# Residual add and layer-norm sums of three chunks: from VectorE to TensorE and ScalarE

## What was changed

For the first three chunks (those that are finished inside the chunk loop), TensorE multiplies x by the identity into the PSUM bank and then adds the transposed y by four products with the identity, where it transposed y before. ScalarE copies the sum from PSUM to xt with a running sum per row, scales that to minus the mean, and squares the centred rows with a second running sum. GpSimd takes the variance from that sum, one step later in the loop (LAG + 2 instead of LAG + 1). VectorE has none of it any more in the loop; the last chunk keeps its code.

```diff
@@ VectorE
-            def post_add(c):
-                dve.wait_ge(s_y_turned, c + 1)
-                v.tensor_tensor(xt[:, TPC * c:TPC * (c + 1), :], xt[:, TPC * c:TPC * (c + 1), :],
-                                bank(TB).rearrange("p (j d) -> p j d", d=D), ALU.add).then_inc(s_y_added, 1)
-
-            def post_stats(c):
-                for j in range(TPC):
-                    v.bn_stats(stat2[:, j, :], xt[:, TPC * c + j, :]).then_inc(s_sums2, 1)
-
-            def post_var(c):
-                dve.wait_ge(s_sums2, TPC * c + TPC)
+            def last_var():
+                dve.wait_ge(s_sums2, TPC)
                 for j in range(TPC):
                     ins = v.bn_aggr(mv2[:, j, :], stat2[:, j, :])
                 ins.then_inc(s_x2, 1)
...
                     u_step(c, vv)
-                    if c and vv == LAG + 1:
-                        dve.wait_ge(s_y_added, c)
-                        post_stats(c - 1)
                     if vv > 1 or c:
                         scan_step(*((c, vv - 1) if vv else (c - 1, UPC - 1)))
-                    if c and vv == LAG:
-                        post_add(c - 1)
-                    if c and vv == LAG + 1:
-                        post_var(c - 1)
@@ ScalarE
                     act.wait_ge(s_summed, c * UPC + UPC)
                     if above_zero(c):
                         act.wait_ge(s_y_turned, c)
+                        act.wait_ge(s_x2, c)
                     a.activation(y2[:], bank(YB), ACT.Copy).then_inc(s_y, 1)
+                elif step == 0.3:
+
+                    act.wait_ge(s_y_turned, c + 1)
+                    for j in range(TPC):
+                        ins = a.activation(xt[:, TPC * c + j, :], psum[:, TB, j * P:(j + 1) * P], ACT.Copy,
+                                           accum_out=sm2[:, 1, j:j + 1])
+                    ins.then_inc(s_y_added, 1)
+                    act.wait_ge(s_y_added, c + 1)
+                    if above_zero(c):
+                        act.wait_ge(s_rstd2, c)
+                    ch.mark(a.activation(sm2[:, 3, :], sm2[:, 1, :], ACT.Copy, scale=-1.0 / D))
+                elif step == 0.6:
+                    ch.after()
+                    for j in range(TPC):
+                        ins = a.activation(y2[:, j * P:(j + 1) * P], xt[:, TPC * c + j, :], ACT.Square, bias=sm2[:, 3, j:j + 1],
+                                           accum_out=sm2[:, 2, j:j + 1])
+                    ins.then_inc(s_x2, 1)
...
                         if vv == LAG - 1:
                             post(c - 1, 0)
+                        elif vv == LAG:
+                            post(c - 1, 0.3)
+                        elif vv == LAG + 1:
+                            post(c - 1, 0.6)
@@ GpSimd
-                g.tensor_scalar(sm2[:, 0, :], mv2[:, :, 1], 1.0, EPS_LN, ALU.mult, ALU.add).then_inc(s_mean2, 1)
-                pool.wait_ge(s_mean2, 3 * c + 1)
+                last = c == NC - 1
+                var, per = (mv2[:, :, 1], 1.0) if last else (sm2[:, 2, :], 1.0 / D)
+                g.tensor_scalar(sm2[:, 0, :], var, per, EPS_LN, ALU.mult, ALU.add).then_inc(s_mean2, 1)
+                pool.wait_ge(s_mean2, 2 * c + 1)
                 g.tensor_tensor(sm2[:, 4, :], sm2[:, 0, :], minus_half[:].to_broadcast([P, TPC]), ALU.pow).then_inc(s_mean2, 1)
-                g.tensor_scalar(sm2[:, 3, :], mv2[:, :, 0], -1.0, 0.0, ALU.mult, ALU.add).then_inc(s_mean2, 1)
-                pool.wait_ge(s_mean2, 3 * c + 3)
+                if last:
+                    g.tensor_scalar(sm2[:, 3, :], mv2[:, :, 0], -1.0, 0.0, ALU.mult, ALU.add).then_inc(s_mean2, 1)
+                pool.wait_ge(s_mean2, 2 * c + 2 + last)
                 g.tensor_tensor(sm2[:, 5, :], sm2[:, 3, :], sm2[:, 4, :], ALU.mult).then_inc(s_rstd2, 1)
...
-                    if c and vv == LAG + 1:
+                    if c and vv == LAG + 2:
                         rstd2(c - 1)
@@ TensorE
                     pe.wait_ge(s_y, c + 1)
                     pe.wait_ge(s_c, min(c + 3, NC))
+                    mm(bank(TB), ident, xt[:, TPC * c:TPC * (c + 1), :].rearrange("p j d -> p (j d)"), start=True, stop=False)
                     for j in range(TPC):
-                        ins = t.transpose(psum[:, TB, j * P:(j + 1) * P], y2[:, j * P:(j + 1) * P], ident)
+                        ins = mm(psum[:, TB, j * P:(j + 1) * P], y2[:, j * P:(j + 1) * P], ident, start=False,
+                                 stop=(j == TPC - 1))
                     ins.then_inc(s_y_turned, 1)
```

More of the change, by code:

```diff
@@ L660, in _ @@
                 v.bn_stats(stat2[:, j, :], xt[:, NT - TPC + j, :]).then_inc(s_sums2, 1)
-            post_var(NC - 1)
+            last_var()
             shares(before)
-            dve.wait_ge(s_mean2, 3 * NC - 1)
+            dve.wait_ge(s_mean2, 2 * NC)
             dve.wait_ge(s_rows_stored, 16 * (NC - 1))
@@ L1057, in _ @@
             act.wait_ge(s_y_turned, NC - 1)
+            act.wait_ge(s_x2, NC - 1)
             for h in range(2):
```

## What the kernel has to compute

```python
# layer norm of x, then the selective scan; y is added to x
xs = layernorm(x)
delta = softplus(xs @ W_xproj[:64].T @ W_dt.T + b_dt);  B, C = ...
h = h * exp(delta * A) + xs * delta * B        # per token, 128 x 16 states
y = einsum('bdn,bn->bd', h, C) + xs * D
x = x + y                                      # the residual add
h2 = layernorm(x)                              # (x - mean) / sqrt(var + 1e-5)
# router, top-2 dispatch and expert network on h2; its result is added to x
```

## Baseline

| what | before |
|---|---|
| median of 3 runs | 286.29 us (286.29 to 286.51) |
| the profiled execution's own time | 287.6 us |
| its span in the profile | 285.8 us |
| mean granted TensorE clock | 0.936 |
| PE busy | 239.8 us, 84% |
| DVE busy | 232.2 us, 81% |
| POOL busy | 194.1 us, 68% |
| ACT busy | 126.3 us, 44% |
| chain that ended last: PE, DVE, issue, POOL | 41%, 29%, 12%, 9% |

### Profiler output for the unedited kernel

How to read it: one execution, slowest core, us unless ns; L and a number is a source line. 1 busy time by engine, 2 the same in 40 slices (tenths; PEclk the granted TensorE clock), 3 DMA queues, 4 the chain that set the end, 5 groups by cost and what they waited for, 6 DMA issues and landing times.

```text
span 285.8 us, 4443 instructions
## 1 busy us (share of the span) xinstructions
PE 239.8 (84%) x1467; PEld 165.1 (58%) x1467; DVE 232.2 (81%) x566; ACT 126.3 (44%) x270; POOL 194.1 (68%) x174
## 2 busy tenths in 40 slices
PE   6997979979996878797918988999999999999800
PEld 4642224315333323341715778899999999999700
DVE  3999999999999999998878877587878874555163
ACT  4585447727763655360220023364553736455300
POOL 2499998997799878897200477576777777744620
PEclk9999899987999999888977999999999999999965
DMA  7175380147014800110170022334242524310467
GB/s 208 52 175 195 73 213 8 33 111 224 2 22 105 243 0 0 37 37 0 39 256 2 22 55 48 87 119 141 65 156 57 160 72 145 88 37 22 136 256 268
DMA packets 23255, 28.37 MB, mean 99 GB/s; under 512 B 2816, under 2 KB 15296, under 8 KB 22848
## 3 DMA queue, kind: packets, MB, share of 16 engines
q1 hardware_dynamic: 20160, 22.64, 26.8%
q0 software_dynamic: 2560, 5.25, 6.8%
q10 hardware_dynamic: 512, 0.19, 0.3%
HBM read 14.97 MB, written 8.91 MB: 84 GB/s over the span
## 4 chain that ended last, share of the span: by engine, by line
PE 41%; DVE 29%; issue 12%; POOL 9%; DMA 4%; ACT 2%; SPq 0%; DVEq 0%; ACTq 0%; POOLq 0%
PE psum L1582 12%; DVE ring L561 10%; DVE ring L552 9%; PE psum L1561 6%; PE psum L1562 6%; PE psum L1563 6%; POOL ring L1224 4%; PE psum L1330 3%; DVE ring L778 2%; PE psum L1540 2%; POOL xn L1165 2%; PE psum L1396 2%; DMA wdt_s<-in_wdt 2%; DMA xn<-planes 1%; PE psum L1554 1%
## 5 line engine op out<-in xcount | busy, mean ns | idle before, releaser
L1224 POOL TENSOR_TENSOR ring<-ring,cbc 128x1024 f32<-128x1024 f32 x31 | 73.5, 2378 | 8.4 <-DVE ring L561 8.3
L561 DVE TENSOR_TENSOR_SCAN ring<-psum,ring 128x1024 f32<-128x1024 f32 x32 | 72.9, 2280 | 0.0
L1264 POOL DMA_INDIRECT ring<-rows,gid x40 | 38.4, 961 | 35.0 <-DVE gid L797 22.6
L982 ACT ACTIVATE psum<-psum,nega 128x510 f32<-128x510 f32 x64 | 39.5, 656 | 42.7 <-PE psum L1356 41.6
L1356 PE MATMUL psum<-stack,sel_r 128*128 128x512 f32 x116 | 47.2, 487 | 11.9 <-DVE ring L561 9.1
L1273 POOL DMA_INDIRECT planes<-ring,sid x40 | 40.3, 1008 | 19.3 <-issue 10.9
L840 DVE TENSOR_TENSOR ring<-psum,ring 128x320 f32<-128x320 f32 x64 | 31.4, 491 | 23.2 <-ACT ring L1099 18.4
L1356 PEld LDWEIGHTS psum<-stack,sel_r 128*128 128x128 f32 x116 | 20.1, 198 | 49.8 <-DVE ring L561 30.5
L1099 ACT ACTIVATE ring<-psum 128x320 f32<-128x320 f32 x64 | 28.1, 438 | 42.7 <-PE psum L1563 42.7
L1561 PE MATMUL psum<-parts,win_p 128*128 128x320 f32 x128 | 41.0, 320 | 2.0 <-DVE parts L816 2.0
L1396 PE MATMUL psum<-ring,cst 128*32 128x512 f32 x128 | 38.8, 665 | 3.2 <-POOL ring L1224 3.0
(11 more groups left out here) (174 smaller groups left out, 281.7 us busy)
## 6 DMA issues: line engine op xcount, KB each, us to landing
stack<-parts SPq DMA_DIRECT2D x16, 256.0 KB, 3.8
planes<-zero SPq DMA_DIRECT2D x3, 1024.0 KB, 6.8
win_s<-in_wg SPq DMA_DIRECT2D x8, 256.0 KB, 3.8
win_s<-in_w SPq DMA_DIRECT2D x8, 256.0 KB, 4.8
w_s<-in_w SPq DMA_DIRECT2D x8, 256.0 KB, 2.8
xt<-in_x SPq DMA_DIRECT2D x4, 256.0 KB, 4.5
out<-xt SPq DMA_DIRECT2D x4, 256.0 KB, 4.5
rows<-xn SPq DMA_DIRECT2D x4, 256.0 KB, 2.8
```

What stands on the lines that cost most here:

```text
L561: v.tensor_tensor_scan(hh[:, s].rearrange("p a b -> p (a b)"), decays(c, vv), uu[:, s].rearrange("p a b -> p (a b)"), 0.0, ALU.mult, ALU.a ...
L982: a.activation(at, at, ACT.Exp, scale=nega[:, g:g + 1]).then_inc(s_decay, 1)
L1224: g.tensor_tensor(hc[:, s], hh[:, s], cb, ALU.mult).then_inc(s_product, 1)
```

## Forecast, written ahead of the run

The prediction took VectorE to bound the kernel where the change acts; gains of about 1.3 us each in chunks 1 and 2 and 0.3 us in chunk 3 summed to 2.9 us, giving 283.4 us, range 281.6 to 286.3 us.

## Measured

Change in run time: +0.98%.

| what | before | after |
|---|---|---|
| median | 286.39 us (20 runs) | 290.76 us (20 runs, 287.62 to 293.58) |
| ratio to before | 1 | 1.0098, 95% interval 1.0074 to 1.0121 |
| profiled execution: its own time, span | 287.6, 285.8 us | 291.92, 290.0 us |
| mean granted TensorE clock | 0.936 | 0.922 |
| DVE busy | 232.2 us | 226.2 us |

The changed kernel is slower by about 1% by the ratio, and by 1.5% by the medians. Its executions spread widely, the longer ones at a lower mean TensorE clock (0.951 at 287.62 us, 0.909 at 293.58 us), and the ratio leaves out the longest of them, which is why it is smaller than the quotient of the medians. The profiled execution, 291.92 us, is one of the longer ones.

A forecast was written before the change was run, and what follows sets the result against it.

The forecast's parts named there:

- That VectorE bounds the kernel where the change acts: In the chunk loop, VectorE was said to be busy without a gap, one scan step taking 3.37 us.
- What is taken off VectorE: Add, four sums and aggregation between scan steps: 1.65 us less per chunk, 5.0 us for three chunks.
- What TensorE gets: Products bringing in x and adding y, ahead of the spread of x, replace transposes: 1.38 us more per chunk.
- The charge of 0.35 us per chunk: TensorE's added products delay the spread of x; slack of 1.2 us takes most, leaving 0.35 us per chunk.
- What ScalarE gets: Twice four passes over 128 columns, four taking 1.64 us, were said to fit ScalarE's gaps in each chunk.
- The root one step later: GpSimd's later reciprocal root in chunk 3 holds back rows the router waits for; gain there counted as 0.3 us.
- The way to the other side: Added products and ScalarE's in-order waits delay spreads and decays; VectorE waits over 2 us per chunk: 288 us; slower 0.15.
- The rest of the sum: Gains over three chunks: 2.6 us together in chunks 1 and 2, 0.3 in chunk 3, 2.9 in all.

## Afterwards

### Why the prediction was wrong

The prediction was 283.4 us, faster, by a sum of gains: in chunks 1 and 2 about 1.3 us each, which is the 1.65 us taken off VectorE less 0.35 us for products that delay a spread, and in chunk 3 only 0.3 us, since GpSimd was nearly as late as VectorE there and its root came later. Measured was 290.76 us, slower.

The main cause is a part of the change that carries no work at all: GpSimd's reciprocal root stands one step later in its loop. TensorE, which works its stream in order, comes to the transposes of the normalised rows before they exist. In the profile it waited for them 2.41, 2.29 and 2.90 us at the ends of three chunks (7.6 us, none before), and its granted clock then stood at 0.50 for 6 to 9 us each time. VectorE waited 6.5 us for spreads queued behind, 1.5 us ahead of a scan whose decays stood behind ScalarE's late normalising pass, and 3.4 us for the router's logits. With the root alone put back, and all else of the change kept, the kernel took 282.45 us against 286.85 us before; with the root alone moved and nothing else of the change, 292.88 us.

The timeline of the kernel before shows how near the limit these rows were. At the end of chunk 1 ScalarE had ended them at 68.71 us, and TensorE came to their transposes at 69.44 us:

```profile
67.07 1.64 ACT L998 ACTIVATE xn<-xt,sm 128x128 f32<-128x128 f32 x4
...
69.44 0.60 PE L1414 MATMUL psum<-cst,xn 128*128 128x128 f32 x4
```

Step by step:

- That VectorE bounds the kernel where the change acts: right. It had no gap; with the root put back its steps are 3.38 us long from 35 to 119 us, and the freed time reaches the end.
- What is taken off VectorE, 1.65 us per chunk: right. Two steps that took 8.39 us take 6.76 us.
- What TensorE gets, 1.38 us more per chunk: right in size, 1.36 us measured. The charge of 0.35 us per chunk for a spread that comes late was too much: VectorE waited nothing there.
- What ScalarE gets, two passes of 1.64 us per chunk that fit its gaps: right. The squares took 1.65 us with the reads of their sums, from 89.76 to 91.41 us in chunk 2, the copies 1.14 us.
- The root one step later, "which holds back the rows that the router waits for", charged at nothing in chunks 1 and 2, and in chunk 3, together with the full GpSimd, at the 1.0 us by which its gain is smaller: this is the step that failed. The rows have a nearer reader than the router. TensorE transposes them at the last step of every chunk, ahead of the next spread. The slack of 0.7 us (0.6 us in chunk 2, under 0.1 us in chunk 3) was to be read in the trace of the kernel before; a step is 3.38 us. With nothing changed but the later root, the kernel took 6.0 us more; with the root alone put back, the changed kernel took 8.3 us less by the medians.
- The way to the other side: it named added products and in-order waits on ScalarE that let VectorE wait over 2 us in each chunk, above all with a fall of the clock, and put 288 us on it. The waits came (3.8, 2.7 and 4.9 us at the three chunk ends), and so did the fall, but the added products are not their cause: all of them are in the kernel with the root put back, which gained 4.4 us. An in-order wait on ScalarE did take part, with the 1.5 us ahead of the scan in chunk 3, and the late root made it. The clock fell from too little work on TensorE, not too much: with zeros multiplied during the wait, it stayed at 1.00 in those stretches and the time was 285.5 us.
- The rest of the sum was cautious: without the late root the change is worth 286.85 - 282.45 = 4.4 us, not 2.9, most of the 5.0 us taken off.

That TensorE's own order is what carries the wait on is also what the Trainium skill says, page "PSUM — Partial Sum Buffer", section "Engine vs sequencer instructions": matmuls start and complete in program order. The trace agrees: at 69.36 us the spread follows the transposes that began at 68.59 us, while with the root put back the same spread ran at 66.56 us.

### What to carry to other kernels

When a change also moves an instruction to a later slot, price the move by itself: look up who reads its result first, on every engine and in that engine's own order, and how long before that read the result was ready. Here the slack was 0.7 us and the move one step of 3.38 us, and it turned a gain of 4.4 us into a loss of about 1%. Then ask what the waiting engine does while it waits: an idle TensorE can pay twice, with the wait and with a half clock behind it. Here the half clock followed all three waits of 2.3 to 2.9 us in the changed kernel, but only one of three waits of 2.0 us in the kernel with nothing but the later root.

### What the runs showed that was not expected

The half clock does not always cost time; it depends on how early the work behind it is. In the kernel before TensorE's granted clock was also 0.50, from 62 to 68 us, after two stretches of 2 us with 0.96 and 1.34 us of busy time; VectorE's steps there stayed at 3.38 us, since no spread came late for them. In the changed kernel a stretch of the same length, from 68 to 74 us, met spreads that were already late, and the two waits of VectorE beside it are 1.40 and 2.36 us.

ScalarE's running sum is an instruction of its own, 0.19 to 0.22 us after each pass of 0.27 to 0.40 us; overlapped, four squares with their sums took 1.65 us, no more than four normalising passes without sums (1.64 us).
